# Counting by matmul in a threshold search: bf16 comparison results, summed over sixteen token tiles on TensorE

## What was changed

The comparison writes bf16 into a tile that is shared with the later `fb`, in two operations of eight token tiles each, and each of them signals TensorE. VectorE's sum over the tiles is gone. In its place TensorE runs sixteen bf16 matmuls (128x128 ones, 128x64 results of one token tile, read at a stride) that add up in one PSUM bank, eight after each signal. The threshold test and the multiplication by the candidate become one operation. GpSimd makes the bf16 ones once.

```diff
--- before.py
+++ after.py
@@ -1967,6 +1967,7 @@
     LO, HI = 32, KEEP // 32
     FEW = 4
     CHUNKS = NT // FEW
+    HALF = NT // 2
     NONE = 2.0 * KEEP
     logits = PS[:, 4, 0:NT * E].rearrange("p (t e) -> p t e", t=NT)
     counted = PS[:, 5, 0:J * E]
@@ -1982,8 +1983,9 @@
         one_r = sb(c, pre + "one_r", [P, NT]); nmr = sb(c, pre + "nmr", [P, NT])
         gate = sb(c, pre + "gate", [P, NT, E]); lm = sb(c, pre + "lm", [P, NT]); ls = sb(c, pre + "ls", [P, NT])
         thr = sb(c, pre + "thr", [P, E], I32); cand = sb(c, pre + "cand", [P, J, E], I32); bits = sb(c, pre + "bits", [P, J, E], I32)
-        ok = sb(c, pre + "ok", [P, J, E]); cnt = sb(c, pre + "cnt", [P, J, E])
-        ge = sb(c, pre + "ge", [P, J, NT, E])
+        ok = sb(c, pre + "ok", [P, J, E]); onesb = sb(c, pre + "onesb", [P, P], BF16)
+        fb_t = sb(c, pre + "fb", [P, 2, FEW * E, HI, 2])
+        ge = fb_t[:, :, :, :, :].rearrange("p h c b f -> p (h c b f)").bitcast(BF16)[:, 0:J * NT * E].rearrange("p (j t e) -> p j t e", j=J, t=NT)
         at = sb(c, pre + "at", [P, 2, NT, E]); scan = [sb(c, pre + "scan%d" % n, [P, 2, 8 + NT, E]) for n in range(2)]
         cntA = sb(c, pre + "cntA", [P, E]); low = sb(c, pre + "low", [P, P])
         slot = sb(c, pre + "slot", [P, NT, E]); hit = sb(c, pre + "hit", [P, NT, E]); gsel = at[:, 0, :, :]
@@ -1995,14 +1997,13 @@
         res = sb(c, pre + "res", [P, 2 * HI * 2])
 
         hot_l = rows[:, :, :, :].rearrange("p h k d -> p h (k d)").rearrange("p h (c e n) -> p h c e n", c=FEW, e=E)
-        fb = ge[:, :, :, :].rearrange("p j t e -> p (j t e)").rearrange("p (h n f) -> p h n f", h=2, f=2).rearrange(
-            "p h (c b) f -> p h c b f", b=HI)
+        fb = fb_t[:, :, :, :, :]
         (w_in, ch_s, mv_s, std_s, std2_s, var2_s, rows_s, sums_s, lgt_s, pool_s, lg_s, le_s, cnt_s, sum_s, rw_s, rwc_s, sh_s, at_s,
-         pre_s, hoth_s, hotl_s, fb_s, part_s, res_s, out_s, gs_s, gt_s, gte_s, top_s) = (sem(pre + n) for n in (
+         pre_s, hoth_s, hotl_s, fb_s, part_s, res_s, out_s, gs_s, gt_s, gte_s, top_s, onesb_s) = (sem(pre + n) for n in (
             "router_in", "dve_chain", "var_ready", "std_ready", "std2_ready", "var2_ready", "rows_ready", "sums_ready",
             "logits_made", "constants_made", "logits_shifted", "exp_ready", "count_ready", "count_summed", "router_summed",
             "router_centred", "shifts_ready", "above_ready", "prefixes_made", "high_marked", "low_marked", "fields_placed",
-            "parts_listed", "list_copied", "list_spread", "gates_chosen", "gate_turned", "gate_copied", "constants_cast"))
+            "parts_listed", "list_copied", "list_spread", "gates_chosen", "gate_turned", "gate_copied", "constants_cast", "ones_cast"))
         A = Flow([PS[:, n, :] for n in range(4)], sem(pre + "r_act_full"), sem(pre + "r_act_free"))
         with nc.Block() as block:
             @block.sync
@@ -2026,6 +2027,7 @@
 
                 pool.iota(bits[:].rearrange("p j e -> p (j e)"), [[1, J * E]], base=0, channel_multiplier=0).then_inc(pool_s, 1)
                 pool.wait_ge(pool_s, 4)
+                pool.tensor_copy(onesb[:], ones[:]).then_inc(onesb_s, 1)
                 for n in range(2):
                     pool.memset(scan[n][:, :, 0:8, :], 0.0).then_inc(pool_s, 1)
                 for b in range(B):
@@ -2071,9 +2073,13 @@
                             mm = pe.matmul(logits[:, b * QT + q, :], xT[:, b % 2, k, q * P:(q + 1) * P], rwc[:, k, :],
                                            start=(k == 0), stop=(k == DT - 1), skip_group_check=True)
                     mm.then_inc(lgt_s, 1)
+                pe.wait_ge(onesb_s, 1)
                 for i in range(STEPS):
-                    pe.wait_ge(cnt_s, i + 1)
-                    pe.matmul(counted, ones[:], cnt[:].rearrange("p j e -> p (j e)"), start=True, stop=True).then_inc(sum_s, 1)
+                    for n in range(NT):
+                        if n % HALF == 0:
+                            pe.wait_ge(cnt_s, 2 * i + n // HALF + 1)
+                        mm = pe.matmul(counted.rearrange("p (j e) -> p j e", j=J), onesb[:], ge[:, :, n, :], start=(n == 0), stop=(n == NT - 1))
+                    mm.then_inc(sum_s, 1)
                 pe.wait_ge(pool_s, 4)
                 pe.wait_ge(at_s, 2)
                 flat = at[:].rearrange("p a t e -> p (a t e)")
@@ -2195,15 +2201,15 @@
 
                     ch.mark(dve.tensor_tensor(cand[:], bits[:], thr[:, None, :].broadcast_to([P, J, E]), ALU.bitwise_or))
                     ch.wait()
-                    ch.mark(dve.tensor_tensor(ge[:], gate[:, None, :, :].broadcast_to([P, J, NT, E]),
-                                              cand[:].bitcast(F32)[:, :, None, :].broadcast_to([P, J, NT, E]), ALU.is_ge))
+                    for n in range(2):
+                        part = slice(n * HALF, (n + 1) * HALF)
+                        dve.tensor_tensor(ge[:, :, part, :], gate[:, None, part, :].broadcast_to([P, J, HALF, E]),
+                                          cand[:].bitcast(F32)[:, :, None, :].broadcast_to([P, J, HALF, E]), ALU.is_ge).then_inc(cnt_s, 1)
                     ch.mark(dve.tensor_single_scalar(bits[:], bits[:], BITS, ALU.logical_shift_right))
                     ch.wait()
-                    dve.tensor_reduce(cnt[:], ge[:].rearrange("p j t e -> p j e t"), AX.X, ALU.add).then_inc(cnt_s, 1)
                     dve.wait_ge(sum_s, i + 1)
-                    ch.mark(dve.tensor_scalar(ok[:].rearrange("p j e -> p (j e)"), counted, KEEP - 0.5, None, ALU.is_ge))
-                    ch.wait()
-                    ch.mark(dve.tensor_tensor(ok[:], ok[:], cand[:].bitcast(F32), ALU.mult))
+                    ch.mark(dve.scalar_tensor_tensor(out=ok[:], in0=counted.rearrange("p (j e) -> p j e", j=J), scalar=KEEP - 0.5,
+                                                     in1=cand[:].bitcast(F32), op0=ALU.is_ge, op1=ALU.mult))
                     ch.wait()
                     ch.mark(dve.tensor_reduce(thr[:].bitcast(F32), ok[:].rearrange("p j e -> p e j"), AX.X, ALU.max))
                     ch.wait()
```

## What the kernel has to compute

```python
k = int(bs * CAPACITY) // n            # 2048 // 8 = 256
scores = jax.nn.softmax(xf @ gate_w.T, axis=-1)
vals, idx = jax.lax.top_k(scores.T, k)
kept_w, kept_idx = vals.T, idx.T
flat_idx = kept_idx.reshape(-1)
y = xf[flat_idx].reshape(k, n, d)
y = (y - mu) * jax.lax.rsqrt(var + LN_EPS) * ln_w + ln_b
h = jax.nn.gelu(jnp.einsum('knd,nfd->knf', y, fc1s) + b1s, approximate=True)
out = (jnp.einsum('knf,ndf->knd', h, fc2s) + b2s) * kept_w[..., None]
xf = xf.at[flat_idx].add(out.reshape(k * n, d))
```

## The kernel as it stood

| what | value |
|---|---|
| median of three runs | 3147.22 us |
| the profiled execution's own time, and its span | 3142.89 us, 3141.1 us |
| busy over the span: TensorE, VectorE, ScalarE, GpSimd | 89%, 49%, 36%, 27% |
| 2047 to 2100 us (the search): TensorE, VectorE, ScalarE busy | 6.88, 43.42, 15.62 us |
| granted TensorE clock: 2020 to 2047, 2047 to 2100, 2100 to 2120, 2120 to 2160 us | 0.69, 0.50, 0.50, 0.84 |
| DMA busy share: 2047 to 2100, 2100 to 2108 us | 0.77, 0.00 |
| fall of the DMA traffic to nothing; last threshold; first matmul on an expert's weights | 2087, 2099.9, 2130.1 us |
| mean weight load over the kernel: 99x128 bf16, 128x128 fp32 (lines 1227 and 2360) | 99 ns, 190 ns |

### Profiler output for the unedited kernel

How to read it: one execution, slowest core, us unless ns; L and a number is a source line. 1 busy time by engine, 2 the same in 40 slices (tenths; PEclk the granted TensorE clock), 3 DMA queues, 4 the chain that set the end, 5 groups by cost and what they waited for, 6 DMA issues and landing times. The chain is left out here.

```text
span 3141.1 us, 42969 instructions
## 1 busy us (share of the span) xinstructions
PE 2796.9 (89%) x14983; PEld 1674.4 (53%) x15036; DVE 1526.3 (49%) x3810; ACT 1142.2 (36%) x2197; POOL 853.5 (27%) x732
## 2 busy tenths in 40 slices
PE   8999868999996899968999999729899999969998
PEld 5555422333333799923333333317655656659997
DVE  4222467877883111177777777271265555440111
ACT  1122322645654233203444444422155444423332
POOL 2000013123101333322121200013257465533332
PEclk9999987999997899969999999859899999979998
DMA  3000024432312899743232230152300000029997
GB/s 119 0 1 1 8 60 80 61 71 54 66 22 62 289 320 322 245 110 76 38 65 45 55 50 5 56 219 37 98 7 4 4 1 1 1 98 338 321 319 213
DMA packets 226227, 309.44 MB, mean 99 GB/s; under 512 B 33060, under 2 KB 176444, under 8 KB 226012
## 3 DMA queue, kind: packets, MB, share of 16 engines
q1 hardware_dynamic: 205516, 273.12, 30.6%
q0 software_dynamic: 20496, 33.57, 4.6%
HBM read 259.10 MB, written 46.66 MB: 97 GB/s over the span
## 5 line engine op out<-in xcount | busy, mean ns | idle before, releaser
L1366 DVE CUSTOM_DVE_ANT_0 PS<-PS,L2a_biasq 128x512 f32<-128x512 f32 x512 | 346.2, 711 | 124.3 <-PE PS L1174 124.0
L1295 ACT ACTIVATE L2a_ex<-PS 128x1024 f32<-128x1024 f32 x256 | 261.4, 1025 | 315.0 <-PE PS L1230 309.5
L1369 DVE TENSOR_REDUCE L1a_mx<-PS 128x1 f32<-128x512 f32 x512 | 326.2, 683 | 55.3 <-PE PS L1174 52.2
L1295 ACT ACTIVATE L1a_ex<-PS 128x1024 f32<-128x1024 f32 x256 | 254.5, 1023 | 235.6 <-PE PS L1227 234.7
L3177 POOL TENSOR_SCALAR L3a_sm<-L3a_sm,L3a_rs 128x128 f32<-128x128 f32 (+3 forms) x256 | 273.9, 1093 | 190.0 <-DVE L3a_rs L3420 185.2
L1227 PE MATMUL PS<-L2a_qst,L2a_kst 99*128 99x512 bf16 x512 | 199.1, 389 | 7.2 <-DMA L2a_qst<-L2a_nT 3.7
L1174 PE MATMUL PS<-L1a_kst,L1a_qst 96*128 96x512 bf16 x512 | 185.7, 399 | 13.7 <-DMA L1a_qst<-L1a_q_parts 12.4
L1174 PE MATMUL PS<-L2a_kst,L2a_qst 96*128 96x512 bf16 x512 | 184.9, 402 | 7.7 <-DVE L2a_mx L1366 5.4
L1230 PE MATMUL PS<-L2a_biask,identb 128*128 128x512 bf16 x459 | 176.7, 385 | 0.0
L1901 ACT ACTIVATE L1f_hT<-PS,L1f_b 128x128 f32<-128x128 f32 x312 | 89.3, 368 | 220.5 <-PE PS L1859 220.5
L1901 ACT ACTIVATE L3f_hT<-PS,L3f_b 128x128 f32<-128x128 f32 x312 | 89.3, 368 | 189.4 <-PE PS L1859 189.3
(11 more groups left out here) (579 smaller groups left out, 4956.5 us busy)
## 6 DMA issues: line engine op xcount, KB each, us to landing
L1f_w<-in_L_ffn_w_dram SPq DMA_DIRECT2D x78, 1024.0 KB, 8.1
L3f_w<-in_L_ffn_expert_w_dram SPq DMA_DIRECT2D x78, 1024.0 KB, 8.0
L1a_kst<-L1a_k_parts SPq DMA_DIRECT2D x96, 128.0 KB, 4.5
L2a_kst<-L2a_k_parts SPq DMA_DIRECT2D x96, 128.0 KB, 4.2
L2f_w<-in_L_ffn_fc1s_dram SPq DMA_DIRECT2D x8, 1024.0 KB
L2f_w<-in_L_ffn_fc2s_dram SPq DMA_DIRECT2D x8, 1024.0 KB
L1a_k_parts<-L1a_parts SPq DMA_DIRECT2D x8, 768.0 KB, 3.5
L1a_qst<-L1a_q_parts SPq DMA_DIRECT2D x96, 64.0 KB, 5.2
```

The lines of the kernel that those rows point to most:

```text
L1295: act.activation(ex[:, n % NE, :], scores[w % 2], ACT.Exp, scale=scale).then_inc(s_exp, 1)
L1366: ins = dve.tensor_tensor_reduce(o, o, biasq[:, q, half * 512:(half + 1) * 512], 1.0, -3e38, ALU.add, ALU.max, mx[:, q, h, half:half + 1])
L1369: ins = dve.reduce_max(mx[:, q, h, half:half + 1], o, AX.X)
```

## Expected

The prediction took the serial chain of ten search steps, nearly all VectorE, as the bound: a step falls from 5.23 to 3.62 us, 1.6 us less, 16 us in ten steps, giving 3131 us, range 3121 to 3139.

## Timing with the edit

Change in run time: -0.92%.

| | median | runs |
|---|---|---|
| before | 3147.02 us | 4 |
| after | 3120.59 us (3113.38 to 3124.7) | 4 |
| ratio | 0.9908, interval 0.9879 to 0.9938 | |
| before, second comparison | 3144.91 us | 11 |
| after, second comparison | 3121.5 us | 6 |

The change made the kernel about 23 us faster: 0.74% of 3144.91 us is 23.3 us, with 18.6 and 28.3 us at the ends of the interval. The predicted 3131 us was 10 us above the first median. The profiled execution after has a span of 3111.6 us.

What follows compares the result with a forecast made beforehand.

Steps and rivals of the forecast that it cites:

- TensorE's share: In each search step of the second expert layer: sixteen bf16 pairs at 0.12 us, 1.92 us for TensorE.
- One condition that the prediction named: Expert weight transfers end about 13 us before the search does; the first weight is read about 30 us after it.
- The prediction's sum: One search step: 0.30 candidates, 0.69 first half, 1.92 TensorE, 0.15 to the test, 0.26 and 0.30 test and maximum: 3.62 us.
- the forecast gain of 16 us: Ten search steps of the second expert layer, each 1.6 us shorter, giving 3131 us.
- The step that failed: Search matmuls: a bf16 pair estimated at 0.12 us, from fp32 pairs at 0.22 us and weight loads of 99 against 190 ns.
- a second case: Search steps: busier TensorE granted the full clock, comparison's halves bound the step, about 2.9 us, 3123 us; no separate chance given.
- The feared way to slower: Search matmuls: bf16 pairs cost as fp32 without overlapping their columns, 0.27 us each, step 6.0 us, 3155 us; no separate chance.

Runs made afterwards that it cites:

- second comparison: The unaltered kernel after timed once more beside the kernel before on another chip: 3121.5 us beside 3144.91 us, ratio 0.9926, interval 0.991 to 0.9941.

## Afterwards

### Why the prediction was right on the chain and wrong on TensorE's share

**Main cause, right.** The kernel got faster because each of ten search steps, which wait for one another, became 2.3 us shorter. The prediction put the ten search steps on the path that sets the end, each waiting for the one before, and said that what leaves a step reaches the end ten times. The search took 52.4 us before and 28.9 us after in both traces of the changed kernel, 23.5 us less, and the timing with more runs (11 before, 6 after) gives 23.3 us (18.6 to 28.3). Behind the search the gain was kept: from the layer's start to the start of the next layer the two traces of the changed kernel took 24.3 and 23.8 us less than that of the kernel before. One condition that the prediction named no longer holds: the experts' weights had landed 13 us before the search ended, and now land about 12 us behind its end. They are still there some 18 us before the first matmul on them, and from the last threshold to that matmul 30.2 us go by as before, so nothing waited for them; but that is the margin left. A step lost VectorE's sum over the token tiles (1.99 us), the 0.13 us between the end of the comparison and that sum, and a separate multiplication with its gap (0.26 us), and paid 0.06 us for cutting the comparison in two: 2.32 us, from 5.21 to 2.89 us in one step of each timeline. With VectorE's sum put back and unused, the search took 41.2 us, which gives back 12.3 of the 23.5 us, and the kernel stayed 13.2 us under the kernel before (8.8 to 17.3); with nothing changed but the test and the multiplication made one operation, the search took 49.5 us.

**The sum mis-sized TensorE's term, and with it what bounds the step.** The prediction's sum gave a step of 3.62 us, of which 16 x 0.12 = 1.92 us for sixteen pairs of a bf16 weight load and its matmul. They took 0.053 us each at the same granted clock of 0.50, which is 64 columns at 1.2 GHz; with a single comparison and all sixteen pairs behind it they took 0.053 us each too, in a step of 3.24 us. Eight of them fit within the second half of the comparison with 0.15 us to spare, so up to there the comparison's 1.29 us set the pace and not TensorE, where the prediction hid the second half of the comparison behind TensorE; only the last eight pairs and the time until their sum can be read are seen, 0.78 us from the end of the comparison to the test, as much as the single fp32 matmul had taken (the prediction read 0.72 us for that one, which runs from the matmul's start and not from the end of VectorE's sum).

The pairs were thus put 16 x 0.067 = 1.07 us a step too dear. Two smaller misses took back about a third of it: the sum had only the first half of the comparison (the second half costs 0.18 us more than the eight pairs beside it), and 0.15 us from the last pair to the test, where 0.78 - 8 x 0.053 = 0.36 us go by beyond the pairs. With 0.053 us a pair and the rest as it stood, it would have given 2.55 us, which is too short. What is left is 0.7 us a step, 7 us in all, by which the forecast gain of 16 us was short. It doesn't by itself lead out of the range, which ended at 3121 us: a gain of 23.3 us from 3147 us is 3124 us. That the first median, 3120.59 us, fell 0.4 us outside lies within the spread of single runs (3113.38 to 3124.7 us); the same kernel timed again had 3121.5 us.

**The step that failed.** It is the price of a bf16 pair, 0.12 us. That was half of the 0.22 us that fp32 pairs took with 8 columns, since a bf16 weight load was shown as lasting half an fp32 one (99 against 190 ns). But durations of overlapped loads are no rate: in the search itself a bf16 load is shown as lasting 132 ns where a pair goes through every 53 ns, and with the comparison results and the ones in fp32 a load is shown as lasting 333 ns where a pass goes through every 215 ns. In this kernel an fp32 pass takes 0.215 us with 64 columns and 0.22 us with 8, and a bf16 pair takes 0.053 us with 64 columns and 0.028 us with 32: between these widths the one doesn't follow its columns at all, the other follows nothing else. The ratio at 64 columns is 4 for a pass, and 8 for a matmul, as the trace shows an fp32 matmul as two passes. The Trainium skill's page "TensorE: Matmul & The Clock Gate", section "Weight-path perf modes — Fast Weight Load (FWL) and DoubleRow", says that the fast weight load is on where there are 128 weights and the type is not FP32, and gives a measured factor of about 2 for it. The two rates agree in direction; the factor can't be set beside them, as no run here loads one type both ways.

**The clock.** The prediction had a second case, the full clock with a step of about 2.9 us. The step came out at 2.89 us, but for another reason: the clock stayed at 0.50 throughout the search with TensorE busy 12.02 of 28 us, and the comparison set the pace of the first half because the pairs were cheap. That the two figures meet is luck.

**The other side, and what is jitter.** The feared way to slower, bf16 pairs that cost as much as fp32 ones (0.27 us each, 3155 us), did not come. Its price for fp32 is real: with results and ones in fp32 a step took 8.77 us and the kernel 3180.91 us beside 3144.53, 40 us slower than before. The first pair of traces showed 29.5 us between their spans. The 6 us beyond the search's 23.5 began ahead of it, and the start of this layer moved between 2020.9 and 2034.0 us over eight traces of kernels whose code ahead of it is the same. In the second trace of the changed kernel the search began 2.3 us later than before. So these 6 us don't belong to the change.

### What to carry to other kernels

A reduction over a long free axis between two dependent steps can go to an idle TensorE as accumulating matmuls against ones, if its values are exact in bf16 (comparison results are) and the work is cut so that the first matmuls run while VectorE makes the rest: here the 1.99 us sum left the step and 0.06 us for the cut came in its place. Then look where the transfers end, as a shorter wait brings their end closer to their first use. Do it in bf16; the same cut in fp32 made this kernel 40 us slower. Price a stream of small matmuls by its rate in a timeline (from first start to last end, less one duration, over the count less one), never by the duration of one weight load.

### What the runs showed of the hardware that was not expected

- A stream of bf16 128x128 weight loads with 64 or 32 columns each ran at 0.053 and 0.028 us a pair at a granted clock of 0.50, the time of the columns alone, so that nothing of the loads is seen. The Trainium skill ("TensorE: Matmul & The Clock Gate", section "Back-to-back issue gap") gives N / 1.2 ns at the cold clock as the gap between matmuls taken by themselves, which is 53 and 27 ns here: these traces agree, with a weight load ahead of each matmul.
- fp32 passes with 128x128 weights ran at 0.215 us with 64 columns and at 0.22 us with 8, at that clock. That this is the weights' side is read from its independence of the columns; no run changed the type of one operand alone.
- Cutting a VectorE comparison of 1024 elements (1.23 us) into two of 512 (0.69 us each) made 1.29 us in all: the second starts 0.09 us before the first one's shown end, so the cut cost 0.06 us, where two halves end to end would have cost 0.15.
- One VectorE operation that reads PSUM and SBUF, tests and multiplies took 0.22 us, no more than the test alone.
